# The last group of four tiles: statistics, normalization and turning tile by tile behind each tile's fc2

### What is the reference?

```
x = x + 0.5 * ffn(layernorm(x))          # ffn: FFT over channels, sparse complex weights, inverse FFT, bias
x = x + attn(layernorm(x))               # attn: layernorm, long convolution over time, residual,
                                         #       layernorm, gelu(g @ fc1.T + b1) @ fc2.T + b2, residual
x = x + 0.5 * ffn(layernorm(x))          # the first ffn once more, with the same weights
```

### What does the change do?

It touches the last group only. VectorE takes aggregate, variance and shift of one tile at a time, right behind that tile's `x2`, and normalizes and splits the tile before the next tile's `x2`; GpSimd takes the reciprocal root of one tile (128x1) at a time. `z3_whole` of the last group writes PSUM banks 2 and 3 in place of 4 and 5 (with a wait for `c12_sum`, after whose last increment fc1 has no more use for them). `second_ffn` of tiles 0 and 1 waits for the bank that it writes, by `x2_ready` of tile 2 or 3, and not for `z3_low` of all four tiles. `x3` of tile 0 stands before the normalization of tile 3 in VectorE's queue. SP's queue keeps its order.

```
+        def z3_bank(g, j):
+            return bank((2 if is_last(g) else 4) + j % 2)
...
             for j in range(GT):
+                pool.wait_ge(x2_var, GROUPS + j)
+                pool.tensor_tensor(va[:, 4, j:j + 1], va[:, 3, j:j + 1], mhalf[:, 0:1], ALU.pow).then_inc(x2_rstd, 1)
                 x2_biased(GROUPS - 1, j, 1)
...
             def z3_norm(g, par, j):
-                if j == 0:
-                    act.wait_ge(x2_coef, g + 1)
+                if is_last(g) or j == 0:
+                    act.wait_ge(x2_coef, g + j + 1)
...
+                if is_last(g):
+                    dve.wait_ge(c12_sum, HP * g + HP)
+                dve.tensor_scalar(z3_bank(g, j), rbuf[par][:, j, :], va[:, 4, j:j + 1], va[:, 5, j:j + 1],
...
                 ins = dve.bn_stats(bn[:, 1, j, :], rbuf[par][:, j, :])
-                if j == GT - 1:
+                if is_last(g):
+                    ins.then_inc(x2_bn, 1)
+                    dve.wait_ge(x2_bn, g + j + 1)
+                    dve.bn_aggr(mv[:, 1, j, :], bn[:, 1, j, :]).then_inc(x2_aggr, 1)
+                    dve.wait_ge(x2_aggr, g + j + 1)
+                    dve.tensor_scalar(va[:, 3, j:j + 1], mv[:, 1, j, 1:2], EPS, None, ALU.add).then_inc(x2_var, 1)
+                elif j == GT - 1:
...
+            def last_z3(j):
+                last_x2_shift(j)
+                z3_whole(GROUPS - 1, j, 1)
+                z3_split(GROUPS - 1, j)
...
                 x2(g, 0, par)
+                if is_last(g):
+                    last_z3(0)
...
                 x2(g, 3, par)
             each_group(dve, step)
-            x2_shift(GROUPS - 1)
-            for j in range(GT):
-                z3_whole(GROUPS - 1, j, 1)
-                z3_split(GROUPS - 1, j)
-            for j in range(GT):
+            x3(GROUPS - 1, 0, 1)
+            last_z3(3)
+            for j in range(1, GT):
                 x3(GROUPS - 1, j, 1)
...
             def second_ffn(g, j):
                 pe.wait_ge(z3t_turned[j % 2], 16 * (2 * g + j // 2 + 1))
-                if j == 0:
+                if is_last(g) and j < 2:
+                    pe.wait_ge(x2_ready, 4 * g + j + 3)
+                elif j == 0:
                     pe.wait_ge(z3_low, 4 * g + 4)
```

More of the change, by code:

```diff
@@ L779, in step @@
                     residual(g + 1, 1 - par)
-                pool.wait_ge(x2_var, g + 1)
-                power(va[:, 4, :], va[:, 3, :], x2_rstd)
+                if not is_last(g):
+                    pool.wait_ge(x2_var, g + 1)
+                    power(va[:, 4, :], va[:, 3, :], x2_rstd)
             each_group(pool, step)
             for j in range(GT):
+                pool.wait_ge(x2_var, GROUPS + j)
+                pool.tensor_tensor(va[:, 4, j:j + 1], va[:, 3, j:j + 1], mhalf[:, 0:1], ALU.pow).then_inc(x2_rstd, 1)
                 x2_biased(GROUPS - 1, j, 1)
@@ L1526, in z3_whole @@
                     dve.wait_ge(z3_low, 4 * g + j - 1 if j >= 2 else 4 * g)
-                dve.tensor_scalar(bank(4 + j % 2), rbuf[par][:, j, :], va[:, 4, j:j + 1], va[:, 5, j:j + 1],
+                if is_last(g):
+                    dve.wait_ge(c12_sum, HP * g + HP)
+                dve.tensor_scalar(z3_bank(g, j), rbuf[par][:, j, :], va[:, 4, j:j + 1], va[:, 5, j:j + 1],
                                   ALU.mult, ALU.add).then_inc(z3_ready, 1)
@@ L1532, in z3_split @@
                 dve.wait_ge(z3_ready, 4 * g + j + 1)
-                dve.tensor_tensor(z3_parts[:, j % 2, 1, :], bank(4 + j % 2), z3_parts[:, j % 2, 0, :], ALU.subtract)\
+                dve.tensor_tensor(z3_parts[:, j % 2, 1, :], z3_bank(g, j), z3_parts[:, j % 2, 0, :], ALU.subtract)\
                    .then_inc(z3_low, 1)
@@ L1560, in x2, with last_x2_shift @@
                     variance(1, x2_aggr, x2_var, va[:, 3, :], g)
+            def last_x2_shift(j):
+                g = GROUPS - 1
+                dve.wait_ge(x2_rstd, g + j + 1)
+                dve.scalar_tensor_tensor(out=va[:, 5, j:j + 1], in0=mv[:, 1, j, 0:1], scalar=-1.0,
+                                         in1=va[:, 4, j:j + 1], op0=ALU.mult, op1=ALU.mult).then_inc(x2_coef, 1)
+                dve.wait_ge(x2_coef, g + j + 1)
             low, high = slice(0, TB), slice(TB, 2 * TB)
@@ L1637, in step @@
                 x2(g, 0, par)
-                if not is_last(g):
+                if is_last(g):
+                    last_z3(0)
+                else:
                     z2_mix(g + 1, 0)
@@ L1642, in step @@
                 x2(g, 1, par)
-                if not is_last(g):
+                if is_last(g):
+                    last_z3(1)
+                else:
                     z2_split(g + 1, 1)
                 x2(g, 2, par)
+                if is_last(g):
+                    last_z3(2)
                 x2(g, 3, par)
             each_group(dve, step)
-            x2_shift(GROUPS - 1)
-            for j in range(GT):
-                z3_whole(GROUPS - 1, j, 1)
-                z3_split(GROUPS - 1, j)
-            for j in range(GT):
+            x3(GROUPS - 1, 0, 1)
+            last_z3(3)
+            for j in range(1, GT):
                 x3(GROUPS - 1, j, 1)
```

### Where does the old version spend its time?

The page is one execution under the profiler, slowest core; times in us unless marked ns, Lnnn a source line. Parts: engine busy times, 40 slices in busy tenths (PEclk is TensorE's granted clock), DMA queues, the critical chain, the costliest instruction groups (busy, mean ns, idle before and its releaser), DMA issues.

```text
span 2089.6 us, 34626 instructions
## 1 busy us (share of the span) xinstructions
PE 1892.5 (91%) x12395; PEld 1187.4 (57%) x12416; DVE 1391.8 (67%) x2450; ACT 919.3 (44%) x1509; POOL 968.4 (46%) x687
## 2 busy tenths in 40 slices
PE   7866777499856999999999999999999999999997
PEld 6432333267645566565766657576565756657563
DVE  4777899877884666656676565666656666665652
ACT  3655777755654244342433424244332433424230
POOL 0665687654443254443535435254443535435351
PEclk9988999899988999999999999999999999999999
DMA  7154333159993223233231332223224221432211
GB/s 252 61 224 179 113 109 121 69 147 286 265 342 100 56 62 72 57 77 85 62 66 51 77 78 80 57 61 71 59 64 96 61 64 54 76 78 81 41 36 40
DMA packets 282955, 210.63 MB, mean 101 GB/s; under 512 B 193058, under 2 KB 227490, under 8 KB 280995
## 3 DMA queue, kind: packets, MB, share of 16 engines
q1 hardware_dynamic: 282788, 208.35, 35.8%
HBM read 103.97 MB, written 66.56 MB: 82 GB/s over the span
## 4 chain that ended last, share of the span: by engine, by line
PE 76%; DVE 10%; DMA 5%; issue 4%; ACT 2%; SPq 1%; POOL 0%; DVEq 0%; ACTq 0%; POOLq 0%; another core or an unknown queue 0%
PE psum L1856 32%; PE psum L1812 28%; PE psum L1721 9%; DMA arena<-in_x 3%; PE psum L1772 2%; PE psum L1684 1%; PE psum L1763 1%; DVE arena L1329 1%; DVE bn L1167 1%; DVE bn L1337 1%; DVE ring L1383 1%; DVE taps L1301 1%; PE psum L1781 1%; ACT taps L914 1%; DVE spare L1308 0%
## 5 line engine op out<-in xcount | busy, mean ns | idle before, releaser
L1856 PE MATMUL psum<-arena 128*128 128x512 f16 x3072 | 668.3, 379 | 0.0
L1812 PE MATMUL psum<-arena 128*128 128x256 f16 x5376 | 599.7, 274 | 42.7 <-DMA arena<-taps 33.4
L1812 PEld LDWEIGHTS psum<-arena 128*128 128x128 f16 x5376 | 526.2, 98 | 119.5 <-issue 44.8
L1856 PEld LDWEIGHTS psum<-arena 128*128 128x128 f16 x3072 | 300.6, 98 | 355.6
L1721 PE MATMUL psum<-m_parts,taps 128*128 128x512 f16 x1536 | 357.2, 389 | 89.7 <-DVE taps L1301 77.5
L763 POOL TENSOR_SCALAR arena<-ring,sc 128x512 f16<-128x512 f32 x192 | 297.9, 1563 | 157.2 <-ACT ring L1010 151.6
L639 POOL TENSOR_TENSOR va<-va,mhalf 128x4 f32<-128x4 f32 x80 | 87.6, 1099 | 585.1 <-DVE va L1160 569.1
L1721 PEld LDWEIGHTS psum<-m_parts,taps 128*128 128x128 f16 x1536 | 150.3, 99 | 270.5 <-issue 110.7
L1024 ACT ACTIVATE ring<-psum 128x256 f32<-128x256 f32 x96 | 36.9, 384 | 362.2 <-PE psum L1812 351.8
L1588 DVE SCALAR_TENSOR_TENSOR arena<-ring,sc,arena 128x512 f16<-128x512 f32 x192 | 177.7, 926 | 11.8 <-POOL arena L763 11.8
L763 POOL TENSOR_SCALAR arena<-spare,sc 128x512 f16<-128x512 f32 x64 | 99.2, 1562 | 182.5 <-ACT spare L1010 180.5
(11 more groups left out here) (189 smaller groups left out, 2411.1 us busy)
## 6 DMA issues: line engine op xcount, KB each, us to landing
arena<-in_x SPq DMA_DIRECT2D x16, 1024.0 KB, 9.7
x_scratch<-arena SPq DMA_DIRECT2D x16, 1024.0 KB, 4.3
taps<-taps_copies SPq DMA_DIRECT2D x64, 256.0 KB, 4.3
y_scratch<-arena SPq DMA_DIRECT2D x32, 512.0 KB, 6.0
arena<-y_scratch SPq DMA_DIRECT2D x15, 1024.0 KB, 5.9
arena<-x_scratch SPq DMA_DIRECT2D x15, 1024.0 KB, 5.5
out<-arena SPq DMA_DIRECT2D x15, 1024.0 KB, 4.4
taps<-taps_copies SPq DMA_DIRECT2D x64, 128.0 KB, 4.4
```

What stands on the lines that cost most here:

```text
L1812: last = pe.matmul(chain(p), w1_sb[i][:, a, k, p * P:(p + 1) * P], gt[:, 4 * i + 2 * b + k, :], start=start and n == 0, stop=stop and n == ...
L1856: last = pe.matmul(bank(4 + j % 2), hid[:, a, hc, j * P:(j + 1) * P], w2_sb[:, b, hc, :], start=(p == 0 and not lower and n == 0), stop=(p ...
```

### How long did it take before?

| | us |
|---|---|
| median of 3 runs | 2094.78 (2092.81 to 2094.83) |
| the profiled execution, its own time | 2091.43 |
| span in the profile, first to last instruction | 2089.6 |
| mean granted TensorE clock | 0.967 of full speed |
| TensorE busy | 1892.5 (91% of the span) |
| VectorE, GpSimd, ScalarE busy | 1391.8, 968.4, 919.3 |

### What did the forecast say?

TensorE bounds the kernel (76% of the chain), idle 11.7 us after the last fc2. Pause 11.0 plus slow start 1.5, 0.1 lost in rounding, give 12.4 us less: 2094.8 to 2082.4 us, range 2078.2 to 2086.4.

### Did it help?

Run time went down by 0.72%.

The changed kernel takes 2079.43 us (median of 4 runs, 2077.89 to 2080.07), the kernel before 2094.81 beside it (4 runs, 2092.81 to 2098.23): 0.9928 of it, 95% interval 0.9916 to 0.9940, that is 12.6 to 17.6 us less. The forecast was 12.4 us less. The profiled execution took 2079.76 us, 11.67 less than the one of before, with a span of 2078.0.

The account below looks back on a forecast made before the run.

Parts of the forecast that it names:

- The hole and what fills it: After the last fc2 TensorE waits 11.7 us for four tiles' statistics-to-turn ways; three, 8.4 us each, fit under fc2.
- Rival 4: Under fc2 of tiles 1 to 3, added work slows the matmuls: 53% would make the kernel 4.2 us slower; chance 0.02.
- rival 3: A misread wait holds the three early turns until fc2's end; time stays at 2094.8 us; chance 0.04.
- The price without that cover: Without fc2 of tiles 1 to 3 to hide under, each early tile's way would cost its 8.4 us.
- Tile 3 as the new critical way: After fc2, tile 3's turn lands at 2071.24; TensorE pauses 0.7 us and ends tile 3 at 2073.9, before 2086.33.
- The slow start: First tile of the last second ffn takes 4.09 us, not 2.59, at reduced clock after the hole; 1.50 us saved.
- Rivals 1 and 2: Tile 3's turn lands late, 2084.8 us, chance 0.08; short pause brings the slow clock, 2083.9 to 2085.0 us, chance 0.08.

Follow-up runs that it names:

- the other order: Changed kernel with x3 of tile 0 put back behind tile 3's normalization: 2080.05 us, ratio 0.9945 to the kernel before; timed again 2079.45 us, 0.9929.
- the second comparison: The changed kernel timed once more, unchanged, against the kernel before: 2081.24 us against 2092.52, ratio 0.9947.

### Why was the prediction right?

**The hole and what fills it**: right. TensorE lacked nothing but the early tiles' turned parts, and the three early ways fit under fc2 without touching it: 7.6 us a tile (2032.53 to 2037.08, and 3.0 to land) where I had 8.4. Rival 4 fell with the window above (31.10 of 31.10 us busy), rival 3 with the chain. The price without that cover was too high: I had 8.4 us for each tile, but with normalization and turns of three tiles behind fc2 the last `x3` comes 8.9 us later in all, since their ways overlap.

**Two things were wanted, not one.** The new waits and banks with statistics by tile, but normalization behind fc2, brought 3.5 us in the tail; statistics and normalization by tile with the old wait brought 6.2, where the same kernel with the new wait brought 13.0 (12.4 in the order of the change). The new banks are part of the last step: only with `z3_whole` out of banks 4 and 5 may the wait for `z3_low` go.

**Tile 3 as the new critical way**: right, to 0.01 us in the sum (forecast 2073.9 - 2062.81 = 11.1 us after fc2, measured 11.10); that it fits so closely is luck, since terms were off that the sum does not show. The power of 128x1 takes 0.55 us and not the 1.04 that I took for the cost of a call; as the prediction says, `x3` of tile 0 stood in the way at either end, and the other order shows what it hid, 0.57 us. And the last tile takes 2.80 us, not 2.59, since behind a pause it counts whole; that ate what the turn gained by landing at 3.04 and not 3.1 us and the shift by starting 0.1 us early.

**The slow start**: right in kind, mis-sized in the split. Of the 1.50 us 1.3 were the clock's; the other 0.2 come from setting a whole tile against the distance between tiles. In parts: the pause went from 11.66 to 0.55 us (tile 1 ends at 2068.77 by the chain, tile 2 2.59 later at 2071.36, tile 3 starts at 2071.91), which gives 11.1; the four tiles took 11.86 us and now 7.75 + 2.80 = 10.55, which gives 1.3. Rivals 1 and 2 did not come true: the turn landed at 3.0 us with two stores issued behind it, and the clock stayed at 1.00. The stores hardly met the turn: a turn by itself moved 202 to 219 GB/s in the middle of its transfer in the trace of before (windows from 2069.6 to 2070.4 us), and here the DMAs moved 204 GB/s up to 2071.2 us; 378 came only in the 0.7 us from there to the landing:

```profile
2070.00:2071.20 1.20, 1.20 (x7) 0.39 (x4) 0.00 (x0) 0.00 (x0) 0.00 (x0) 1.00 1.05 204
2071.20:2071.90 0.70, 0.15 (x1) 0.00 (x0) 0.52 (x1) 0.00 (x0) 0.00 (x0) 1.00 1.08 378
```

Behind pauses of 0.57, 1.36 and 1.93 us the last or first tile ran at full clock; behind those of 4.5 us and more it did not. The Trainium skill (TensorE: Matmul & The Clock Gate, A second HAM failure mode: psum-queue depth-cycling) tells of a kernel whose short idles between groups of matmuls made the clock swing; the 0.57 us ahead of tile 3 did not do that here.

**The time.** 2082.4 was forecast, 2079.43 measured. The tail explains 12.4 of the 15.4 us between the medians. The other 3 are not in the tail, and no run shows them to be the change's: the second comparison gave 11.1, and in the profiled pair fc2 of the last group began 0.8 us later with the change, which is why that pair differs by 11.67.

### What carries over to other kernels?

Where a pipeline's last turn has no next turn to hide behind, do its follow-up work by piece under the last long producer; then only the last piece's way and its consumer remain exposed, and the floor is the consumer's own time. Look for the wait that demands all pieces, and for the buffer that is its reason: moving the work without freeing the buffer gave half, and freeing it with the normalization left behind fc2 gave 3.5 us. In the remaining way, check what stands ahead of each step in its queue: 0.57 us more lay in one instruction's place, which only the trace could show.

### What did the runs show that was not expected?

The price of a pause differs. The first tile, 2.79 to 2.80 us at full clock, took 4.09 us after a pause of 11.7 us, 5.08 after 4.54 and 4.63 after 6.88: the longest pause was the cheapest of the three. What differs is how long the lower level lasts behind the restart. Over the first tile the granted clock was 0.67 on average, 0.54 (the window with all four low parts awaited) and 0.59 (the window with normalization at the end):

```profile
2069.30:2073.90 4.60, 4.59 (x13) 1.73 (x14) 1.20 (x2) 0.81 (x1) 1.26 (x1) 0.59 0.60 116
```

The length of each window times the share that is missing gives 4.2 x 0.33 = 1.4, 5.0 x 0.46 = 2.3 and 4.6 x 0.41 = 1.9 us, and the tiles were 1.30, 2.29 and 1.84 us slower than at full clock: the clock is the whole price. Why the level came back sooner in one trace than in another is not shown.

Pauses of about 2 us go either way, and their length does not decide: between two groups, the 234 matmuls behind a pause of 1.98 us took 27.38 us in the trace of before, and 25.79 behind one of 2.31 us in the first trace with normalization at the end (TensorE in order of time):

```profile
1348.99 27.38 PE L1812 MATMUL psum<-arena 128*128 128x256 f16 x234 [1.98 <-issue]
```

```profile
1708.18 25.79 PE L1841 MATMUL psum<-arena 128*128 128x256 f16 x234 [2.31 <-issue]
```

Such pauses of 1.2 to 2.3 us come at every second group inside the loop, where the profile names nothing that TensorE waits for; in five of the ten traces one of them brought the lower clock, and 1.6 us more. Most of the scatter that the times show is older, though. The first group's fc2 (its 180 matmuls in a row) already began anywhere from 681.6 to 688.1 us in the ten traces, whose work up to there is the same, and the last group's from 2019.7 to 2026.5; from the one to the other the traces differ by 3.2 us at most. What makes the early scatter, and what these pauses wait for, was not tried.
